# Gates copied over 64 partitions by DMA in the first expert stage

### What does this kernel compute?

```python
def _L0_ffn_ref(x, gate_w, gate_b, w1, b1, w2, b2, gamma, beta):
    B, S, H, F, E, K = (8, 1024, 64, 128, 16, 2)
    gate_logits = x @ gate_w + gate_b
    topk_vals, topk_idx = jax.lax.top_k(gate_logits, K)
    topk_w = jax.nn.softmax(topk_vals, axis=-1)
    h = jax.nn.relu(jnp.einsum('bsh,ehf->bsef', x, w1) + b1)
    expert_out = jnp.einsum('bsef,efh->bseh', h, w2) + b2
    sel = jnp.take_along_axis(expert_out, topk_idx[:, :, :, None], axis=2)
    moe = jnp.sum(topk_w[..., None] * sel, axis=2)
    y = x + moe
    ...
h = h + _L0_ffn_ref(_layernorm(h, axis=-1), ...)
```

### Which lines change?

The bf16 parts, the picking matrix, the spreading matmuls and their PSUM bank go away. The gates are turned as float32 by TensorE into 32 rows (16 of each half), ScalarE keeps them as one float32 tile, and the SyncE queue issues, per quad and expert, two DMAs that each read one row (384 float32, on one partition) 64 times and write it to 64 partitions of a ring of four tiles. VectorE multiplies from that ring in place of PSUM.

```diff
-        rows, groups, ring = 3 * 2 * E0, E0 // 2, 4
+        rows, groups, ring = 2 * E0, E0 // 2, 4
+        wide_gate = sb("wide_gate", [P, ring, QN])
-        parts_t = sb("parts_t", [rows, 2, QN], BF16)
-        parts_t32 = sb("parts_t32", [rows, 2, QN])
-        pick = sb("pick", [rows, E0, 2, D], BF16)
+        gate_t = sb("gate_t", [rows, 2, QN])
...
         @block.sync
+            for q in range(chip.quads):
+                for e in range(E0):
+                    if e == 0:
+                        sp.wait_ge(gate_t_ready, q + 1)
+                    if e >= ring:
+                        sp.wait_ge(xg_ready[e - ring], q + 1)
+                    elif q:
+                        sp.wait_ge(xg_ready[E0 - ring + e], q)
+                    for b in range(2):
+                        row = gate_t[E0 * b + e:E0 * b + e + 1, q % 2, :]
+                        sp.dma_start(wide_gate[64 * b:64 * b + 64, e % ring, :],
+                                     row.unsqueeze(1).to_broadcast([1, 64, QN])).then_inc(wide_loaded[e], 16)
...
             def turn_gates(q):
-                pe.wait_ge(parts_ready, q + 1)
+                pe.wait_ge(gates_ready, q + 1)
                 for j in range(3):
-                    last = nc.tensor.matmul(chip.psum[0:rows, 6, j * P:(j + 1) * P],
-                                            parts[:, j, :, :].rearrange("p a e -> p (a e)"), ident_b[:, :],
-                                            start=True, stop=True)
-                last.then_inc(parts_done, 1)
-
-            def spread_gates(u, q, e):
-                if e == 0:
-                    pe.wait_ge(parts_t_ready, 2 * q + 1)
-                if e:
-                    pe.wait_ge(xg_ready[e - 1], q + 1)
-                elif not at_start(q):
-                    pe.wait_ge(xg_ready[E0 - 1], q)
-                for b in range(2):
-                    last = nc.tensor.matmul(chip.psum[64 * b:64 * b + 64, 5, 0:QN], pick[:, e, b, :],
-                                            parts_t[:, u, :], start=True, stop=True)
-                last.then_inc(spread_done[e], 1)
+                    last = nc.tensor.transpose(chip.psum[0:rows, 6, j * P:(j + 1) * P],
+                                               work["gate"][:, 2 * j:2 * j + 2, :].rearrange("p b e -> p (b e)"),
+                                               op["ident"])
+                last.then_inc(turned, 1)
...
                     hidden(u, q, 2 * g)
                     hidden(u, q, 2 * g + 1)
-                    spread_ahead(u, q, 2 * g + 3, more)
...
             def keep_gates(u, q):
-                act.wait_ge(parts_done, q + 1)
-                for copy in (parts_t, parts_t32):
-                    nc.scalar.activation(copy[:, u, :], chip.psum[0:rows, 6, 0:QN], ACT.Copy).then_inc(parts_t_ready, 1)
+                act.wait_ge(turned, q + 1)
+                if not (isinstance(q, int) and q < 2):
+                    act.wait_ge(wide_loaded[E0 - 1], 32 * q - 32)
+                nc.scalar.activation(gate_t[:, u, :], chip.psum[0:rows, 6, 0:QN], ACT.Copy).then_inc(gate_t_ready, 1)
...
             def gated(u, q, e):
-                dve.wait_ge(spread_done[e], q + 1)
+                dve.wait_ge(wide_loaded[e], 32 * q + 32)
...
-                nc.vector.tensor_tensor(xg[:, e % ring, :], chip.psum[:, 5, 0:QN], xa[:, u, :],
+                nc.vector.tensor_tensor(xg[:, e % ring, :], wide_gate[:, e % ring, :], xa[:, u, :],
                                         ALU.mult).then_inc(xg_ready[e], 1)
```

More of the change, by code:

```diff
@@ L44 @@
           ("f0_gate_w", 2 * E0), ("f0_gate_b", 6 * E0), ("f0_rank", 6 * E0),
-          ("f0_w1", E0 * F0), ("f0_fold", P), ("f0_w2", E0 * D), ("f0_b2", P), ("f0_pick", 2 * E0),
+          ("f0_w1", E0 * F0), ("f0_fold", P), ("f0_w2", E0 * D), ("f0_b2", P),
           ("f0_gamma", 1), ("f0_beta", 1),
@@ L830, in experts0 @@
         work |= {n: sb(n, [P, 6]) for n in ("best1", "best2", "first", "gap", "ratio", "whole", "w1", "w2")}
-        remains = sb("remains", [P, 2, 3, 2 * E0])
-        parts = sb("parts", [P, 3, 3, 2 * E0], BF16)
-        parts_t = sb("parts_t", [rows, 2, QN], BF16)
-        parts_t32 = sb("parts_t32", [rows, 2, QN])
-        ident_b = sb("ident_b", [P, P], BF16)
-        pick = sb("pick", [rows, E0, 2, D], BF16)
+        gate_t = sb("gate_t", [rows, 2, QN])
         hid = sb("hid", [P, ring, 2, QN])
-        set_up, fold_done, fold_kept, fold_biased = sem("set_up"), sem("fold_done"), sem("fold_kept"), sem("fold_biased")
+        fold_done, fold_kept, fold_biased = sem("fold_done"), sem("fold_kept"), sem("fold_biased")
         scored = sem("scored")
-        steps = [sem(f"step{n}") for n in range(23)]
+        steps = [sem(f"step{n}") for n in range(19)]
         gap_ready, ratio_ready = sem("gap_ready"), sem("ratio_ready")
-        gates_ready, parts_ready, parts_done, parts_t_ready = (
-            sem("gates_ready"), sem("parts_ready"), sem("parts_done"), sem("parts_t_ready"))
+        gates_ready, turned, gate_t_ready = sem("gates_ready"), sem("turned"), sem("gate_t_ready")
         hid_done = [sem(f"hid_done{e}") for e in range(E0)]
@@ L847, in experts0 @@
         expert_done = [sem(f"expert_done{e}") for e in range(E0)]
-        spread_done = [sem(f"spread_done{e}") for e in range(E0)]
+        wide_loaded = [sem(f"wide_loaded{e}") for e in range(E0)]
         xg_ready = [sem(f"xg_ready{e}") for e in range(E0)]
@@ L924, in base @@
             def base(u, q):
-                pe.wait_ge(parts_t_ready, 2 * q + 2)
+                pe.wait_ge(gate_t_ready, q + 1)
                 if not at_start(q):
@@ L929, in base @@
                     nc.tensor.matmul(chip.psum[64 * b:64 * b + 64, 4, 0:QN], op["f0_b2"][0:rows, 64 * b:64 * b + 64],
-                                     parts_t32[:, u, :], start=True, stop=False)
+                                     gate_t[:, u, :], start=True, stop=False)
             def output(u, q, e):
@@ L937, in output @@
                 last.then_inc(expert_done[e], 1)
[L939 to L943, removed]
             def quad(u, q, more):
@@ L971, in quad @@
                         output(1 - u, q - 1, E0 - 2)
-                    spread_ahead(u, q, 2 * g + 4, more)
                     if g:
@@ L980, in quad @@
                         score(1 - u, q + 1)
-            pe.wait_ge(set_up, 2)
             norm.centre(0, chip.h_quad(0))
@@ L987, in _ @@
             turn_gates(0)
-            for e in range(3):
-                spread_gates(0, 0, e)
             pe.wait_ge(fold_kept, 4)
@@ L1054, in _ @@
         def _(dve):
[L1055 to L1058, removed]
             def gates(q, between):
@@ L1073, in gates @@
                 dve.wait_ge(scored, q + 1)
+                if not at_start(q):
+                    dve.wait_ge(turned, q)
                 flat = scores[:, :, :]
@@ L2885, in pack_operands @@
         "f0_w2": w["L0_ffn_w2"].transpose(1, 0, 2).reshape(F0, -1),
-        "f0_b2": np.tile(diagonal(w["L0_ffn_b2"], rows=E0)[0:2 * E0], (3, 1)),
-        "f0_pick": np.tile(np.eye(2 * E0).reshape(2 * E0, 2, E0).transpose(0, 2, 1).reshape(2 * E0, -1), (3, 1)),
+        "f0_b2": diagonal(w["L0_ffn_b2"], rows=E0)[0:2 * E0],
         "f0_gamma": twice(w["L0_ffn_gamma"][:, None]), "f0_beta": twice(w["L0_ffn_beta"][:, None]),
```

### What did one profiled run look like?

The page is one execution under the profiler, slowest core; times in us unless marked ns, Lnnn a source line. Parts: engine busy times, 40 slices in busy tenths (PEclk is TensorE's granted clock), DMA queues, the critical chain, the costliest instruction groups (busy, mean ns, idle before and its releaser), DMA issues. The chain is left out here.

```text
span 4545.5 us, 65605 instructions
## 1 busy us (share of the span) xinstructions
PE 4059.4 (89%) x21484; PEld 2171.3 (48%) x21484; DVE 2225.9 (49%) x5527; ACT 2401.2 (53%) x6577; POOL 719.5 (16%) x1013
## 2 busy tenths in 40 slices
PE   3499899999999999999998989988798989979998
PEld 1277333333333344444346743333477777754444
DVE  2367444444444433343346744444366666654444
ACT  0177454545444533333456755565477777765554
POOL 5511000000000000000231100000243433321111
PEclk7699999999999999999999989999899999989999
DMA  8600000000000000000000000000000000000000
GB/s 265 211 6 0 1 1 0 0 0 0 0 0 0 1 0 0 0 0 0 0 0 0 0 0 1 0 0 0 1 1 0 0 0 0 0 1 13 14 14 16
DMA packets 48155, 61.87 MB, mean 14 GB/s; under 512 B 29012, under 2 KB 43604, under 8 KB 47828
## 3 DMA queue, kind: packets, MB, share of 16 engines
q1 hardware_dynamic: 34646, 27.16, 2.0%
q0 software_dynamic: 6144, 20.98, 1.6%
q10 hardware_dynamic: 7296, 12.85, 1.0%
HBM read 54.68 MB, written 6.29 MB: 13 GB/s over the span
## 5 line engine op out<-in xcount | busy, mean ns | idle before, releaser
L1018 ACT ACTIVATE f_hid<-psum 128x384 f32<-128x384 f32 x1024 | 425.0, 492 | 391.1 <-PE psum L921 390.0
L1100 DVE TENSOR_TENSOR f_xg<-psum,f_xa 128x384 f32<-128x384 f32 x512 | 284.9, 557 | 463.2 <-PE psum L909 458.8
L935 PE MATMUL psum<-f_hid,weights_b_sbuf 128*64 128x384 f32 x2048 | 416.4, 485 | 0.0
L921 PE MATMUL psum<-f_xg,f_folded 64*128 64x384 f32 x2048 | 400.9, 510 | 0.0
L2436 POOL TENSOR_SCALAR a_query_b<-a_query,weights_c_sbuf 128x384 f32<-128x384 f32 x256 | 314.5, 1246 | 489.1 <-DVE a_query L2345 489.1
L1293 PE MATMUL psum<-a_spread,weights_b_sbuf 128*128 128x384 f32 x512 | 373.3, 864 | 0.8 <-ACT a_y L1371 0.8
L2311 ACT ACTIVATE a_prob<-psum,a_peak 128x192 f32<-128x192 f32 x768 | 313.0, 447 | 13.5 <-DVE a_peak L2390 13.5
L2187 PE MATMUL psum<-a_key,a_query_b 128*128 128x192 f32 x1536 | 279.5, 332 | 6.5 <-issue 6.2
L2187 PEld LDWEIGHTS psum<-a_key,a_query_b 128*128 128x128 f32 x1536 | 252.9, 191 | 41.2 <-issue 24.5
L921 PEld LDWEIGHTS psum<-f_xg,f_folded 64*128 64x128 f32 x2048 | 176.7, 186 | 196.8 <-issue 128.6
L909 PE MATMUL psum<-f_parts_t,f_pick 96*64 96x384 bf16 x1024 | 180.9, 349 | 67.1 <-DVE f_xg L1100 57.5
(11 more groups left out here) (307 smaller groups left out, 8133.6 us busy)
## 6 DMA issues: line engine op xcount, KB each, us to landing
emb_image<-images SPq DMA_DIRECT2D x8, 1568.0 KB, 13.7
emb_image<-images ACTq DMA_DIRECT2D x8, 1568.0 KB, 18.9
weights_c_sbuf<-pack_c SPq DMA_DIRECT2D x1, 4415.0 KB, 13.2
out<-f_tokens SPq DMA_DIRECT2D x64, 64.0 KB, 1.7
weights_b_sbuf<-pack_b SPq DMA_DIRECT2D x1, 2950.5 KB, 12.4
emb_gathered<-neighbours,emb_index POOLq DMA_INDIRECT x128, 6.8
out<-f_tokens SPq DMA_DIRECT2D x64, 32.0 KB, 2.0
embed_sbuf<-embed SPq DMA_DIRECT2D x1, 256.0 KB
```

What stands on the lines that cost most here:

```text
L921: nc.tensor.matmul(chip.psum[:, 2 * (e % 2) + b, 0:QN], folded[half, e * F0:(e + 1) * F0], xg[half, e % ring, :], start=True, stop=True).t ...
L935: last = nc.tensor.matmul(chip.psum[64 * b:64 * b + 64, 4, 0:QN], op["f0_w2"][:, e * D:(e + 1) * D], hid[:, e % ring, b, :], start=False, ...
L1018: last = nc.scalar.activation(hid[:, e % ring, b, :], chip.psum[:, 2 * (e % 2) + b, 0:QN], ACT.Relu)
L1100: nc.vector.tensor_tensor(xg[:, e % ring, :], chip.psum[:, 5, 0:QN], xa[:, u, :], ALU.mult).then_inc(xg_ready[e], 1)
```

### How fast was the old version?

| | before |
|---|---|
| median of 3 runs | 4550.36 us (4549.72 to 4553.95) |
| the profiled execution | 4547.2 us, its span 4545.5 us |
| TensorE busy | 4059.4 us, 89% of the span |
| VectorE busy | 2225.9 us, 49% |
| ScalarE busy | 2401.2 us, 53% |
| moved by DMA | 61.87 MB in the whole span |
| the first expert stage, by its spreading matmuls | from 499.7 to 1588.4 us |

### Faster or slower?

Slower: a run takes 13.9% more time than it did.

| | before | after |
|---|---|---|
| median | 4550.04 us (4 runs, 4542.64 to 4553.95) | 5182.65 us (4 runs, 5179.91 to 5187.21) |
| ratio | | 1.1394, 95% interval 1.1374 to 1.1413 |
| span of the profiled execution | 4545.5 us | 5182.6 us |
| the first expert stage | 1,090.3 us | 1,722.2 us |
| what follows it | 2,955.5 us | 2,955.6 us |

The kernel became 632.6 us slower by the medians. The spans of the two traces differ by 637.1 us, and their windows put 1,722.2 - 1,090.3 = 631.9 us of it into the stage of the change. What follows the stage moved by 0.1 us; the other 5.1 us lie ahead of it, as the window of after begins with the first copy at 504.8 us and that of before with the first spreading matmul at 499.7.

The account below looks back on a forecast made before the run. TensorE's queue order was taken to bound the first expert stage; 16 x 4.6 = 73.6 us of copies a quad in place of 34.2, times 32, adds 1,260 us: 5,810 us, between 5,100 and 7,200; slower 0.82.

Parts of the forecast that it names:

- What bounds the kernel before: First expert stage, 34.22 us a quad: bound by the order of TensorE's queue, with TensorE busy 32.17 us and DMA idle.
- What the change puts on the path: First expert stage: 32 added copies a quad, 98,304 bytes each, needed by each expert's hidden product; 1,260 us added.
- The mutual waiting: First expert stage: spreading product waits for VectorE to free the PSUM bank, VectorE for that product; 458.8 of 463.2 us idle.
- the copy's price: Each gate copy from one partition: a sixteenth of 342 GB/s, 21.4 GB/s, so 4.6 us a copy.
- The two halves: An expert's two copies read different partitions and may overlap: 73.6 us a quad; if they queue up, far more.
- The volume: Copies of a quad: 3.1 MB, nothing by volume, 9.2 us at the widest load's 342 GB/s.
- The way to a faster kernel: One-partition reads no slower than spread, copies land in about 1.7 us; half or more of 248 us returns: 4,400 us; faster 0.15.
- the ring: Gate tiles ahead of the hidden product: only four experts of buffer run ahead, so copies lie on the path; no separate size.

### Why was the prediction right, and which term was too large?

**The outcome.** The prediction said slower, 5,810 us between 5,100 and 7,200; 5,183 us were measured. The direction and the cause held, a limit at the source of the copies on the path of every expert. The size did not: 1,260 us were forecast to be added, and 633 us were, half of that.

**What bounds the kernel before.** The prediction read TensorE's queue as the limit of the stage, with the spreading product and VectorE's multiplication waiting for each other. That TensorE is the limit held: with the copies made fast (their reads spread over 64 partitions of a weight tile, so that the gates are not the true ones) and the spreading matmuls gone, a quad fell from 34.22 to 29.24 us with TensorE busy 29.22 us of it. The mutual waiting was the smaller part, since TensorE was busy 32.17 of the 34.22 us already.

**What the change puts on the path.** The main cause of the slowdown is that each copy reads one partition 64 times, and that such a source gives about 29 GB/s, though the sixteen DMA engines moved 108 GB/s in the same stage when the same copies read 64 partitions. An expert's two copies of 98,304 bytes therefore take 3.35 us, sixteen experts 53.6 us, where the quad took 34.2 us; the stage went from 1,090.3 to 1,722.2 us, 632 us more, which accounts for the whole slowdown. Three runs show it. The same DMAs with their reads spread over 64 partitions took 4397.43 us, below the 4550 us of before. With both halves of an expert reading one partition the rate halved to 30 GB/s and the kernel took 6834.09 us. With the halves reading two neighbouring partitions it was the same, 6826.03 us, so that the limit is shared by neighbours.

**The term that was mis-sized: the copy's price.** Lacking a row with a single source, the prediction took a sixteenth of the widest load's rate, 21.4 GB/s, and so 4.6 us per copy and 5,810 us. Measured are 29.3 GB/s and 3.35 us in the mean. The excess 16 x (4.6 - 3.35) x 32 = 640 us is nearly the whole error of 5,810 - 5,183 = 627 us. The rate of one load, timed from its issue to its landing and divided by 16, was too low a measure of what one source gives. The figure that the prediction quoted from the Trainium skill ("SBUF — State Buffer", Door 1), 27.6 GB/s for one port, was closer, and by it the kernel came out at 5,280 us. The traces agree with it more nearly than the mean says: experts follow one another 3.6 us apart, 27.3 GB/s, and only every fourth comes after 2.6 us, where the row of the next copies lies in another group of four partitions.

**The two halves.** They were assumed to overlap because they read different partitions. They did, 59 GB/s together. But the reason given was too weak: different partitions are not enough, since neighbouring ones gave 30 GB/s together. That the layout puts the two rows 16 partitions apart saved the kernel from some 6,830 us, and for the prediction that was luck.

**The volume.** 3.1 MB a quad was called nothing by volume, and for the engines together it is: the same volume with spread reads passed at 108 GB/s, hidden behind TensorE.

**The way to a faster kernel.** It was priced at about 4,400 us on the condition that reads of one partition cost no more than spread ones. The price was right (4397.43 us where the copies read 64 partitions and kept up, 157 us gained of the 248 us that the spreading had cost with its idle time), the condition false.

**What else might have set the pace.** SyncE takes 1.638 us to issue a copy, two of them nearly the 3.35 us of an expert, and looks like the limit. It is not: the same issue takes 0.597 us where the reads are spread and 3.564 us where both halves read one partition. The issue follows the pace of the copies, as if it waited for room behind the earlier ones; that reason is argued, the lengths are measured. Nor is it the ring, whose four places the prediction named: with eight the kernel took 5187.59 us, as with four. The granted clock of the stage fell from 1.00 (2.4 GHz) to 0.82 in the mean, part of the time being at 1.2 GHz (0.50 from 510 to 520 us, with TensorE busy 5.61 of the 10 us). This is an effect and not a cause: SyncE's queue waited once in the stage, 5.8 us for the first gates, and never for VectorE or TensorE, so that a slower TensorE could not hold the copies back, and at a mean clock of 0.81 TensorE is still busy only 39.62 of the 53.61 us of a quad.

### What carries over to other kernels?

Before a DMA replaces a broadcast on TensorE, price it by what its source can give, not by the volume against the rate of all engines: a row read 64 times from one partition came at 29 GB/s here, and two copies in flight from neighbouring partitions shared 30 GB/s. Where rows that are read at the same time lie decides the rate: 16 partitions apart gave twice the rate of neighbours. Only these two distances were tried, so test the one that you use. A copy pays on its own engine only while its pace stays under that of the engine it relieves, here 53.6 us against the 29.2 us that TensorE needs for a quad without the spreading.

### What did the runs show of the hardware?

- The busy share of the DMA engines is not what they move: 0.89 busy at 59 GB/s with each half reading one partition, 0.85 at 30 GB/s with both reading the same, and 0.45 at 108 GB/s with the reads spread. So a packet that waits for its source seems to count as busy: the same packets of the queue, in number and bytes, took 11.9% of the time of 16 engines over 4,408 us with the reads spread, and 31.5% of it over 5,183 us with each half reading one partition.
- SyncE's time to issue the same kind of DMA was 0.597, 1.638 and 3.564 us in these three cases. A long issue need not mean that the issuer is slow.
- A repeated read is paid in full each time: 64 reads of one 1,536-byte row cost 98,304 bytes at the source. A second copy of the same row took the time per expert from 3.35 to 6.57 us.
- Partitions share what a source gives: copies from partitions e and e with its lowest bit flipped, and two copies from the same one, both came at 30 GB/s together. The gaps between landings, 7.2 us and before every fourth 4.7 us, fit groups of four partitions at 27.3 GB/s; that grouping was not tried by itself.
